# Graph attention: the exponential weights also in PSUM, and an earlier condition for the one-hots

### Which function is being tuned?

```python
def _one_head(x, e0, e1, W_h, a_h, n):
    d = W_h.shape[1]
    h = x @ W_h
    s_dst = h @ a_h[:d]
    s_src = h @ a_h[d:]
    logits = jax.nn.leaky_relu(s_dst[e0] + s_src[e1], NEG_SLOPE)
    m = jax.ops.segment_max(logits, e0, num_segments=n)
    ex = jnp.exp(logits - m[e0])
    denom = jax.ops.segment_sum(ex, e0, num_segments=n) + EPS
    alpha = ex / denom[e0]
    return jax.ops.segment_sum(alpha[:, None] * h[e1], e0, num_segments=n)
```

### What was edited?

ScalarE computes each batch's exponentials twice: first into a third 128-column part of the PSUM bank `ps_scan`, then, as before, over the scores in `got`, which TensorE still sums. `exp_ok` therefore counts two per batch. The weighing starts after the first of them and takes its second operand from PSUM. Before it writes there, ScalarE also waits for `run_back`, TensorE's last write to that bank in the step. TensorE's first sum of a batch waits for the second exponential. The one-hots of the next batch no longer wait for `summed` (TensorE's sums of the batch before last); their wait for `floats_ok` (ScalarE's copies) stays.

```diff
-        ps_fresh, ps_score = ps_scan[:, 0:P], ps_scan[:, P:2 * P]
+        ps_fresh, ps_score, ps_exp = (ps_scan[:, s * P:s * P + P] for s in range(3))
...
                         act.wait_ge(z_ok, q + 1)
+                        if ahead is not None:
+                            act.wait_ge(run_back, ahead + 1)
+                        nc.scalar.activation(ps_exp, z[:, :, :].rearrange("p t h -> p (t h)"), ACT.Exp).then_inc(exp_ok, 1)
                         nc.scalar.activation(got[q % 3][:, :, D:ROW], z[:, :, :], ACT.Exp).then_inc(exp_ok, 1)
...
                     def total(j):
+                        if j == 0:
+                            pe.wait_ge(exp_ok, 2 * q + 2)
                         pe.wait_ge(weighed, q * GROUPS_IN + j + 1)
...
                 def members(q, j):
                     if j == 0:
-                        wait_past(dve, summed, (q - 1) * BP)
                         wait_past(dve, floats_ok, (q - 1) * GROUPS_IN)
...
                 def weigh(q, j):
                     if j == 0:
-                        dve.wait_ge(exp_ok, q + 1)
+                        dve.wait_ge(exp_ok, 2 * q + 1)
                     rows = got[q % 3][:, j * TGRP:j * TGRP + TGRP, 0:D].rearrange("p t (h d) -> p t h d", h=HEADS)
-                    by = got[q % 3][:, j * TGRP:j * TGRP + TGRP, D:ROW].unsqueeze(3).to_broadcast([P, TGRP, HEADS, HD])
+                    by = ps_exp.rearrange("p (t h) -> p t h", h=HEADS)[:, j * TGRP:j * TGRP + TGRP, :].unsqueeze(3).to_broadcast(
+                        [P, TGRP, HEADS, HD])
                     v.tensor_tensor(rows, rows, by, ALU.mult).then_inc(weighed, 1)
```

### Where does the old version spend its time?

One profiled execution on the slowest core, in us unless ns is written; L12 is line 12 of the kernel. 1 busy time (PEld: TensorE's weight loads), 2 busy tenths in 40 slices (PEclk: granted clock), 3 DMA queues, 4 the chain that ended last, 5 costly groups with the idle time before them and its releaser, 6 DMA issues. The chain is left out here.

```text
span 7227.1 us, 78608 instructions
## 1 busy us (share of the span) xinstructions
PE 3794.4 (53%) x18079; PEld 2658.6 (37%) x18079; DVE 3740.0 (52%) x10105; ACT 873.9 (12%) x2426; POOL 4626.9 (64%) x4365
## 2 busy tenths in 40 slices
PE   3465988836566656257980653333323333335555
PEld 1133543224444444244650343333323333332533
DVE  9997479987777777730129542222232222224501
ACT  0001310002222222121110310000000000002110
POOL 0584777887777777567776647777757777770022
PEclk9875998557777777658995865555555555555577
DMA  1000100013333334302221011111131111121023
GB/s 45 1 1 15 50 15 3 1 40 96 92 91 92 91 91 89 64 20 82 71 61 28 12 19 26 26 26 26 26 28 26 25 26 26 26 25 3 0 68 87
DMA packets 259596, 296.12 MB, mean 41 GB/s; under 512 B 122924, under 2 KB 192744, under 8 KB 259416
## 3 DMA queue, kind: packets, MB, share of 16 engines
q0 software_dynamic: 157216, 209.78, 14.7%
q1 hardware_dynamic: 102200, 84.17, 3.9%
HBM read 243.73 MB, written 49.92 MB: 41 GB/s over the span
## 5 line engine op out<-in xcount | busy, mean ns | idle before, releaser
L509 POOL DMA_INDIRECT sorted<-row,slot x1455 | 1688.8, 1161 | 874.1 <-issue 462.7
L1318 POOL DMA_INDIRECT conv_got<-gcn_table,conv_slot x1760 | 1707.5, 970 | 666.1 <-issue 535.9
L1345 PE MATMUL conv_ps_sum<-conv_got,conv_member 128*128 128x64 f32 x3520 | 863.7, 427 | 1447.6 <-DMA conv_got<-gcn_table,conv_slot 1445.5
L1345 PEld LDWEIGHTS conv_ps_sum<-conv_got,conv_member 128*128 128x128 f32 x3520 | 783.6, 328 | 1527.7 <-issue 1500.5
L1419 POOL DMA_INDIRECT attend_got<-hs,other x928 | 1028.8, 1109 | 347.9 <-issue 269.0
L1360 DVE TENSOR_TENSOR work<-work,conv_ps_sum 128x64 f32 x1760 | 383.6, 218 | 1644.3 <-PE conv_ps_sum L1345 1517.9
L1507 PE MATMUL attend_ps_sum<-attend_got,attend_memberF 128*128 128x264 f32 x1856 | 666.1, 520 | 453.7 <-DVE attend_got L1561 246.8
L1507 PEld LDWEIGHTS attend_ps_sum<-attend_got,attend_memberF 128*128 128x128 f32 x1856 | 449.6, 255 | 616.4 <-DVE attend_got L1561 525.3
L1333 ACT COPY conv_slot<-other 128x4 int32 (+1 forms) x440 | 84.2, 193 | 2199.6 <-DMA conv_got<-gcn_table,conv_slot 2120.8
L1337 DVE TENSOR_TENSOR conv_member<-ramp,local 128x512 f32<-128x512 f32 x440 | 312.1, 710 | 0.1
L1816 POOL DMA_INDIRECT chosen_rows<-work,choose_place x49 | 48.2, 983 | 368.2 <-DVEq L2412 353.6
(11 more groups left out here) (523 smaller groups left out, 6417.4 us busy)
## 6 DMA issues: line engine op xcount, KB each, us to landing
conv_got<-gcn_table,conv_slot POOLq DMA_INDIRECT x1760, 2.5
sorted<-row,slot POOLq DMA_INDIRECT x1455, 2.2
experts_w<-in_L_ffn_w SPq DMA_DIRECT2D x16, 1024.0 KB
attend_got<-hs,other POOLq DMA_INDIRECT x928
X<-in_x SPq DMA_DIRECT2D x2, 6144.0 KB
expert_rows<-route_zero SPq DMA_DIRECT2D x1, 7808.0 KB, 26.3
hs<-l_rows SPq DMA_DIRECT2D x48, 132.0 KB
experts_x<-expert_rows SPq DMA_DIRECT2D x16, 384.0 KB
```

The source lines that it names most:

```text
L509: pool.indirect_dma_start(out=k.graph[n].slots, out_offset=bass.IndirectOffsetOnAxis(ap=k.slot[n][:, c:c + 1], axis=0), in_=k.row[n][:, c: ...
L1318: pool.indirect_dma_start(out=self.got[b][:, j, :], out_offset=None, in_=self.table, in_offset=bass.IndirectOffsetOnAxis(ap=self.slot[b][: ...
L1345: last = self.nc.tensor.matmul(ps_sum[j][:, 0:self.width], self.member[b][:, j, :], self.got[b][:, j, :], start=True, stop=True)
```

### What were the times without the change?

| | |
|---|---|
| median of 3 runs | 7259.75 us (7256.9 to 7271.57) |
| profiled execution | 7228.76 us, span 7227.1 us |
| first weighing of two successive batches starts at | 2605.93 and 2629.82 us |
| weighing (L1561, VectorE, 128x1024 float32) | 232 times, mean 1219 ns |
| fetch (L1419, GpSimd) | 928 times, 1028.8 us busy, mean 1109 ns; idle before it 347.9 us, of which 269.0 us issue |
| one-hots (L1552, VectorE) | 232 times, mean 697 ns |
| addition of sums (L1545, VectorE, reads PSUM) | 464 times, mean 426 ns |
| exponential of the weights (L1449, ScalarE, 128x128) | 0.31 us in the batch read |

### What was expected?

The prediction took VectorE to set the pace in attention, with GpSimd's fetches close behind at 22.4 us a batch. Saving about 2.1 us a batch, 118 us over 56, gave 7259.75 - 118 = 7142 us, range 7112 to 7187.

### Faster or slower?

The edit saved 1.6% of the run time.

| | before | after |
|---|---|---|
| median | 7264.18 us (7256.9 to 7271.57, 4 runs) | 7155.73 us (7131.04 to 7163.33, 4 runs) |
| ratio | | 0.9843, 95% interval 0.9823 to 0.9864 |
| first to last weighing of the attention stage | 1602.2 to 2970.8: 1368.6 us | 1605.0 to 2864.4: 1259.4 us |

The kernel is 108.5 us faster, and the stage in which the change acts accounts for it: 1368.6 - 1259.4 = 109.2 us in the two profiled executions. (As wholes, these two differ by 7228.76 - 7131.04 = 97.7 us: outside the span from the first to the last weighing, the changed kernel's execution took 11.5 us longer.) The forecast was 7142 us.

The account below looks back on a forecast made before the run.

Parts of the forecast that it names:

- The wait was not needed, and it was on the path: Attention, VectorE's one-hots: their wait for TensorE's last sum, 122.5 us in 56 waits, can go; they start 2.24 us earlier.
- The fetches would have become the next limit: Attention, GpSimd: slow fetches need 22.4 us a batch, above VectorE's new period of 21.8 us.
- Weights in PSUM free the fetches: Attention, GpSimd: fetches beside weighings fall from 1.93 to 0.95 us, so 16 make 20 us a batch.
- The weighing's own cost and the second exponential: Attention: the weighing stays at 1.22 us on VectorE; ScalarE's second exponential, about 0.3 us, lies off the path.
- the way to a slower kernel: Weighing from PSUM costs VectorE over 0.53 us more; at 0.7 us more, about 7300 us; chance of slower 0.04.
- What comes back: Attention, VectorE: the next wait takes back only about 0.1 us a batch, leaving about 2.1 us, 118 us over 56.
- The worth of the dropped wait alone: Attention: if fetches stay as slow, the period ends at 22.4 us; about 1.4 us a batch kept, 80 us: 7180 us.

### Why was the prediction right, and where a term was off?

**Main cause.** VectorE's one-hots no longer wait 122.5 us for TensorE's sums, and GpSimd's fetches became short enough to keep up: 968 ns on the mean instead of 1109, because the weighing reads its weights from PSUM. Neither half does it by itself. With the wait dropped alone the kernel took 0.9929 of its time (7320.88 to 7271.32 us); with the weights in PSUM alone it took 0.9995 (7315.92 us); with both it took 0.9843 (7264.18 to 7155.73 us, in other runs than the two halves).

**The wait was not needed, and it was on the path: right.** I had read that ScalarE's copies of the old one-hots ended at 2614.09 us while the wait lasted to 2622.59. In the changed kernel the one-hots have no idle time before them, and the median batch takes 21.67 us instead of 23.88.

**The fetches would have become the next limit: right.** The forecast set VectorE's new period, 21.8 us, against 22.4 us for sixteen slow fetches. With the wait dropped alone, GpSimd's waits for sums fell from 67.7 to 5.8 us, and VectorE's scan waited 62.6 us on the chain that begins with a transfer.

**Weights in PSUM free the fetches: right.** With everything as in the change, but the second set of weights in SBUF, a fetch issued 0.12 us into a weighing took 1.93 us; with it in PSUM, 0.95 us. The time was 0.9930 of the kernel before, that of the dropped wait alone. With the weights in PSUM, fetches and gaps came to 20.0 us a batch, as forecast. The Trainium skill's page "SBUF — State Buffer", section "Who interferes with whom", says that a VectorE instruction with two SBUF inputs contends with a GpSimd instruction that reads SBUF, and that one with at most one SBUF input (outside certain modes) does not. The traces agree with that rule, 1.93 against 0.95 us (a fetch takes its row numbers from `other`, an SBUF tile); which port is held cannot be seen in them.

**The weighing's own cost and the second exponential: right.** The weighing took 1216 ns from PSUM and 1219 from SBUF, so the way to a slower kernel, over 0.53 us more for each of 232 weighings, did not open. It waited for the exponentials 0.4 us in all.

**What comes back: mis-sized.** Of the 122.5 us I let about 0.1 us a batch come back, some 5 us, and forecast 118; measured were 108.5 by the medians and 109.2 in the stage. The scan's new wait is 12.0 us and the additions wait 118.0 - 108.6 = 9.4 us more, 21.4 us together. I had taken one batch for all. In most batches the scan's input is ready in time, but in five TensorE's last sums fell at half its clock (3.86 us instead of 2.02) and the scan waited about 1.0 us each time; in the one of them read, the sums also came 0.76 us late for the addition, and the batch took 23.62 us instead of 21.54. Before, the dropped wait covered these late sums. Another 4.8 us of the scan's 12.0 fell in one batch near the end, where a transfer landed late. Of the additions' 9.4 us, the five batches hold 3.7; where the rest arose was not traced. That the forecast missed by 9 us and not by 17 is in part luck: over the stage VectorE's own instructions took 1043.4 - 1038.2 = 5.2 us less, and its additions waited 33.4 - 29.8 = 3.6 us less for VectorE itself, and I had counted neither.

**The worth of the dropped wait alone: mis-sized.** I gave 80 us, from 22.4 us of fetch and issue time against a period of 23.9 us; it measured 49.6 us. The row to read was GpSimd's own wait for sums, 67.7 us over the stage: if the fetches stay as long and as far apart, GpSimd can finish them earlier by hardly more than that. The last one started at 2869.1 us instead of 2918.9, 49.8 us earlier: 5.8 us of the wait stayed, and the gaps between issues grew from 269.0 to 276.6 us. In the kernel before, from the first fetch to the last, 1555.0 to 2918.9 us, they took 23.5 us a batch and not 23.9, since GpSimd fills three buffers at the start of the stage without waiting: part of the difference of the periods had gone into that lead. The last batches also lost time to late transfers: the last fetch was issued by 2870.0 us, ScalarE's copy that needs it could start only at 2884.65, and the scan waited 15.3 us in the last three batches.

### What carries over to other kernels?

When a wait on the pacing engine is taken away, compute the pace of the runner-up first: here it stood 1.5 us a batch behind (22.4 against 23.9), and without its own relief more than half of the gain would have been lost (0.71% of the time saved with the wait dropped alone, 1.57% with both). What dropping a wait can bring while another engine stays as it is, is limited by about that engine's idle time (67.7 us here, of which 49.6 came), and the difference of the two periods can promise more (80 us). If GpSimd issues indirect transfers beside VectorE instructions whose two inputs both lie in SBUF, look for fetches whose end follows the end of a VectorE instruction, and try one input in PSUM.

### What did the runs show of the hardware that I had not expected?

**Late transfers.** The last fetches of the stage keep the DMA engines busier and move fewer bytes a second. With the wait dropped alone, an ordinary stretch and one near the end (columns as in the stretches above; the last two are the DMA share and GB/s):

```profile
2700.00:2800.00 100.00, 60.27 (x429) 45.75 (x428) 79.35 (x226) 23.48 (x54) 78.67 (x71) 0.80 0.35 96
2815.00:2885.00 70.00, 36.94 (x261) 28.03 (x257) 47.46 (x133) 12.72 (x30) 43.15 (x40) 0.79 0.97 81
```

The DMA engines are busy 0.97 of the time for 81 GB/s, against 0.35 for 96. The kernel before shows the same at its end (0.97 and 80 GB/s), and so does the changed one:

```profile
2760.00:2830.00 70.00, 42.66 (x333) 32.70 (x332) 56.23 (x157) 16.86 (x41) 38.01 (x40) 0.82 0.99 82
```

What it costs differs. With the wait dropped alone, where the fetches have no lead, three batches near the end took 26.3 to 27.1 us; in the changed kernel one took 26.3 us, with the scan waiting 4.8 us; in the kernel before the scan did not wait. Why these transfers are slow was not tried.

**One-hots hold up fetches too.** In the kernel with the weights in PSUM alone, a fetch issued 0.12 us into the one-hots (bf16, both inputs in SBUF):

```profile
2622.58 2.55 DVE L1557 TENSOR_TENSOR attend_member<-ramp_b,local 128x512 bf16<-128x512 bf16 x4 [2.19 <-PE attend_ps_sum L1512]
2622.70 1.40 POOL L1419 DMA_INDIRECT attend_got<-hs,other  x1 [0.30 <-issue]
```

It took 1.40 us, not 0.95: held up for about one of the four instructions, each about 0.64 us, and not for all of them.

**TensorE's clock and the batch.** In the batch of 23.62 us the granted clock was 0.72 on the mean, in that of 21.54 us 0.86. In the last sums it was 0.50 (1.2 GHz) in the first and 1.00 (2.4 GHz) in the second; ahead of them TensorE had been idle 0.93 and 1.14 us. So a batch of the changed kernel can end in sums of either speed, and its length varies more than before: leaving out the last two, 21.3 to 23.6 us, where 42 of 57 took 23.8 to 24.0 us before.
